# Twelve of 32 paths read out by ScalarE, four of them added by accumulating DMAs, and batch 0 brought in before the normalisation is known

### Which function is being tuned?

```python
# layer 0, x is (4, 256, 56, 56); P = 32 paths, H_DIM = 4
y = einsum('bchw,kc->bkhw', x, w1) + b1;  y = relu(bn(y))
y = grouped_conv3x3(y, w2, groups=32) + b2;  y = relu(bn(y))
y = einsum('bphxy,pch->bpcxy', y.reshape(B, 32, 4, H, W), w3) + b3
y = relu(bn_paths(y))              # (4, 32, 256, 56, 56), never stored
s = sum(y, axis=1) + x
x = bn(s)                          # needs mean and variance of all of s
# layer 1, per batch, N = 3136
q, k, v = Wq x, Wk x, Wv x
out = gamma * softmax(q^T k) v + x
```

### Which lines change?

ScalarE takes 12 of the 32 paths and VectorE 20. Of ScalarE's 12 outputs of a chunk, numbers 0, 3, 6 and 9 are added to the chunk's copy of x in SBUF by accumulating DMAs that GpSimd issues, each after the one before it has landed. GpSimd adds the other eight to each other (seven additions) and then adds the copy of x (an eighth). A buffer that a DMA reads is free for ScalarE when that DMA has landed. The ring stays at four buffers. The first chunk is still added up by VectorE alone.

After the paths, batch 0's s is loaded into a tile that lies clear of what the paths use: six chunks before the last sums are finished, the seventh right after its own sum. It is normalised, split and spilled by chunks of 448 with a ring of three. Only t is projected before the first scores; batch 0's v is loaded from the spill and computed between the first scores, as for the later batches.

```diff
-N_ACT = 10
+N_ACT = 12
+BY_DMA = (0, 3, 6, 9)
+BY_POOL = [k for k in range(N_ACT) if k not in BY_DMA]
...
 # GpSimd, one chunk
                 for k in range(N_ACT):
                     pool.wait_ge(act_read, n * N_ACT + k + 1)
-                    if k:
-                        pool.wait_ge(pool_added, ACTRING + n * N_ACT + k)
-                    pool.tensor_tensor(sums[b][:, :, :],
-                                       act_out[(b * N_ACT + k) % ACTRING][:, :, :],
-                                       (sums[b] if k else x_again[b % 2])[:, :, :],
-                                       ALU.add).then_inc(pool_added, 1)
+                    out_k = act_out[k % ACTRING][:, :, :]
+                    if k in BY_DMA:
+                        at = BY_DMA.index(k)
+                        if at:
+                            pool.wait_ge(x_acc[b % 2], ACC * m + 16 * at)
+                        pool.dma_start(x_again[b % 2][:, :, :], out_k, accum_op=ALU.add)\
+                            .then_inc(x_acc[b % 2], 16)
+                    elif k != BY_POOL[0]:
+                        at = BY_POOL.index(k) - 1
+                        if at:
+                            pool.wait_ge(pool_added, n * P_ADDS + at)
+                        pool.tensor_tensor(acc, out_k,
+                                           acc if at else act_out[BY_POOL[0] % ACTRING][:, :, :],
+                                           ALU.add).then_inc(pool_added, 1)
+                pool.wait_ge(x_acc[b % 2], ACC * (m + 1))
+                pool.wait_ge(pool_added, n * P_ADDS + P_ADDS - 1)
+                pool.tensor_tensor(acc, acc, x_again[b % 2][:, :, :], ALU.add).then_inc(pool_added, 1)
...
 # ScalarE, before it overwrites a buffer
-                    act.wait_ge(pool_added, n * N_ACT + k + 1)
+                    if user in BY_DMA:
...
+                            act.wait_ge(x_acc[i], ACC * m + 16 * (BY_DMA.index(user) + 1))
+                    else:
+                        act.wait_ge(pool_added, c * P_ADDS + max(1, BY_POOL.index(user)))
...
 # SyncE: batch 0 brought in
+            for j in range(NCH - 1):
+                load_first(j)
             for b in range(BATCH):
                 finish(NCH - 1, b, sums_after(NALL - BATCH + b + 1, N_DVE - 1), False)
+                if b == 1:
+                    sp.wait_ge(s_stored[0], 16 + 16 * NCH)
+                    load_first(NCH - 1)
...
 # TensorE: the projections before the first scores (was: t and v, for pieces of two chunks)
+            for j in range(NCH):
+                pe.wait_ge(xp_split, j + 1)
+                for h in range(HALVES):
...
+                        pairs += [(at_hi[:, k, o], xh), (at_hi[:, k, o], xl), (at_lo[:, k, o], xh)]
+                    products(ps[:, u % SRING, 0:CHUNK], pairs).then_inc(proj_done, 1)
...
-            scores_of(0, None)
+            scores_of(0, -1)
```

More of the change, by code:

```diff
@@ L48 @@
 ALONE = PATHS - HALF_DVE
+LEAD = ALONE - N_DVE
+EXTRA = 1
 ACTRING = 4
+BY_DMA = (0, 3, 6, 9)
+BY_POOL = [k for k in range(N_ACT) if k not in BY_DMA]
+P_ADDS = len(BY_POOL)
+ACC = 16 * len(BY_DMA)
 SUMS = 4
@@ L82 @@
 ONE = 1
[L84 to L87, removed]
+XP_RING = 3
+USLACK = SRING - 1
 def row_items(row):
@@ L107, in period_items @@
             row, at = (m - 2, d + N_DVE - SHIFT) if d < SHIFT else (m - 1, d - SHIFT)
+            if m == 1 and d < SHIFT:
+                row, at = 0, d - SHIFT
+            if row == 0:
+                at += LEAD
             d += 1
@@ L116, in sums_after @@
     if isinstance(row, int) and row == 0:
-        return N_DVE - ALONE + at + 1
+        return EXTRA + at + 1
     if isinstance(row, int) and row == NALL:
-        return row * N_DVE + at // 2 + 1
-    return row * N_DVE + at + 1
+        return EXTRA + ALONE + (row - 1) * N_DVE + at // 2 + 1
+    return EXTRA + ALONE + (row - 1) * N_DVE + at + 1
 def slot_user(m, pos):
@@ L253, in conv_attention_kernel @@
     p_sum = place("p_sum", [PART, CHUNK])
+    o_at = cursor[0]
     o_buf = place("o_buf", [PART, HALVES, CHUNK])
@@ L260, in conv_attention_kernel @@
     assert max(l0_end, l1_end) <= nc.sbuf_usable_end, (l0_end, l1_end, nc.sbuf_usable_end)
[L262 to L267, removed]
+    xp_f = place("xp_f", [PART, NCH, HALVES, CHUNK], at=pad_at[1])
+    xp_at = pad_at[1] + NCH * wide
+    xp_hi = [place(f"xp_hi{i}", [PART, HALVES, CHUNK], F32R, at=at)
+             for i, at in enumerate((xp_at, xp_at + 2 * wide, o_at))]
+    xp_lo = [place(f"xp_lo{i}", [PART, HALVES, CHUNK], F32R, at=at)
+             for i, at in enumerate((xp_at + wide, xp_at + 3 * wide, xn_hi_at))]
+    assert xp_at + 4 * wide <= xv_at
     ps = nc.alloc_psum_tensor("ps", [PART, 8, 512], F32)
@@ L298, in conv_attention_kernel @@
                             taps_lo[:, t:t + w]))
[L300 to L329, removed]
     taps_made = sem("taps_made")
@@ L379, in conv_attention_kernel @@
     x_again_in = [sem(f"x_again_in{i}") for i in range(2)]
+    x_acc = [sem(f"x_acc{i}") for i in range(2)]
     z_act_done = sem("z_act_done")
@@ L396, in conv_attention_kernel @@
     proj_lo = sem("proj_lo")
-    xp_spilled = [sem(f"xp_spilled{i}") for i in range(2)]
+    xp_spilled = [sem(f"xp_spilled{i}") for i in range(XP_RING)]
     xn_loaded = sem("xn_loaded")
@@ L549, in _ @@
             load_x(0, 2)
-            sp.wait_ge(pool_added, ACTRING + N_ACT + 1)
+            sp.wait_ge(pool_added, 2 * P_ADDS)
             load_x(0, 3)
@@ L565, in _, with load_first @@
                     finish(j, b, sums_after(j * BATCH + b + 1, N_DVE - 1), True)
+            def load_first(j):
+                sp.dma_start(xp_f[:, j], s_spill[:, :, j * CHUNK:(j + 1) * CHUNK])\
+                  .then_inc(xp_loaded[j // (NCH - 1)], 16)
+            for b in range(BATCH):
+                sp.wait_ge(staged_in[b], 16 * 3 * BLOCKS * NCH)
+            sp.wait_ge(s_stored[0], 16 * NCH)
+            for j in range(NCH - 1):
+                load_first(j)
             for b in range(BATCH):
                 finish(NCH - 1, b, sums_after(NALL - BATCH + b + 1, N_DVE - 1), False)
+                if b == 1:
+                    sp.wait_ge(s_stored[0], 16 + 16 * NCH)
+                    load_first(NCH - 1)
             for i in range(SUMS):
@@ L622, in load_residual @@
                   .then_inc(xr_loaded, 16)
-            def spill_piece(q):
-                sp.wait_ge(xp_split, q + 1)
-                w = PIECES[q]
+            load_residual(0)
+            for j in range(NCH):
+                sp.wait_ge(xp_split, j + 1)
                 for t, spill in ((xp_hi, hi_spill), (xp_lo, lo_spill)):
[L629 to L644, removed]
+                    sp.dma_start(spill[:, :, j * CHUNK:(j + 1) * CHUNK],
+                                 t[j % XP_RING][:, :, :].bitcast(F32))\
+                      .then_inc(xp_spilled[j % XP_RING], 16)
+                if 2 <= j < 2 + XP_RING:
+                    sp.wait_ge(xp_spilled[j - 2], 2 * 16)
+                    if j < 4:
+                        load_query(0, SKIPPED + j - 2)
+                    if j >= 3:
+                        load_values(0, j - 3)
+            for i in range(XP_RING):
+                sp.wait_ge(xp_spilled[i], 2 * 16 * ((NCH - 1 - i) // XP_RING + 1))
             sp.dma_start(xn[:, :, :], s_spill[:, :, NCH * CHUNK:(NCH + 1) * CHUNK])\
               .then_inc(xn_loaded, 16)
+            for q in range(2, VGROUPS):
+                load_values(0, q)
             for b in range(BATCH):
@@ L683, in _ @@
         def _(pool):
-            for free, n in ((pool_added, ACTRING + N_ACT), (sum_added, ONE), (out_added, ONE)):
+            for free, n in ((pool_added, P_ADDS), (sum_added, ONE), (out_added, ONE)):
                 pool.sem_inc(free, n)
@@ L725, in sum_chunk @@
                 pool.wait_ge(x_again_in[b % 2], (j * 2 + b // 2 + 1) * 16)
+                m, acc = j * 2 + b // 2 - (b % 2 == 0), sums[b][:, :, :]
                 for k in range(N_ACT):
                     pool.wait_ge(act_read, n * N_ACT + k + 1)
-                    if k:
-                        pool.wait_ge(pool_added, ACTRING + n * N_ACT + k)
-                    pool.tensor_tensor(sums[b][:, :, :],
-                                       act_out[(b * N_ACT + k) % ACTRING][:, :, :],
-                                       (sums[b] if k else x_again[b % 2])[:, :, :],
-                                       ALU.add).then_inc(pool_added, 1)
[L735 to L739, removed]
+                    out_k = act_out[k % ACTRING][:, :, :]
[15 more added lines that the diff above has]
+                pool.tensor_tensor(acc, acc, x_again[b % 2][:, :, :], ALU.add).then_inc(pool_added, 1)
+            for n in range(1, NALL):
+                sum_chunk(n // BATCH, n % BATCH)
             def add_residual(g):
@@ L856, in relu_chunk @@
                     act.wait_ge(z_act_done, n * N_ACT + k + 1)
-                    act.wait_ge(pool_added, n * N_ACT + k + 1)
```

(145 more changed lines are left out.)

17 lines of the change are left out of this document (8 added, 9 removed).

### Where does the old version spend its time?

How to read it: one execution, slowest core, us unless ns; L and a number is a source line. 1 busy time by engine, 2 the same in 40 slices (tenths; PEclk the granted TensorE clock), 3 DMA queues, 4 the chain that set the end, 5 groups by cost and what they waited for, 6 DMA issues and landing times.

```text
span 2991.7 us, 47074 instructions
## 1 busy us (share of the span) xinstructions
PE 2769.1 (93%) x12817; PEld 2341.4 (78%) x12817; DVE 2269.2 (76%) x3380; ACT 1695.2 (57%) x3114; POOL 1476.3 (49%) x1005
## 2 busy tenths in 40 slices
PE   6996688888888699999999999999999999999997
PEld 3885455556665589899889999989898888899996
DVE  3416799999999668777867787776877776677777
ACT  4314455555553456666656666655666665666665
POOL 3000799999996024444524445451444443344445
PEclk9998798888887799999999999999999999999998
DMA  6000222222221401111241111133111124000000
GB/s 191 0 0 0 63 59 71 73 76 66 73 77 34 178 32 62 53 45 43 80 148 50 44 55 62 43 115 102 62 43 55 43 69 139 28 26 25 25 25 19
DMA packets 120961, 183.48 MB, mean 61 GB/s; under 512 B 22498, under 2 KB 110882, under 8 KB 120866
## 3 DMA queue, kind: packets, MB, share of 16 engines
q1 hardware_dynamic: 120866, 182.32, 19.4%
HBM read 111.57 MB, written 51.38 MB: 54 GB/s over the span
## 4 chain that ended last, share of the span: by engine, by line
PE 74%; issue 11%; DVE 9%; ACT 2%; POOL 1%; DMA 1%; SPq 1%; DVEq 1%; POOLq 0%; ACTq 0%
PE ps L1332 73%; DVE buf L1140 5%; DVE p_lo L1213 1%; POOL buf L730 1%; DVE p_f L1280 1%; DMA x_ring<-in_x 1%; ACT path_w L830 1%; DMA xq_lo<-lo_spill 1%; SPq L485 0%; PE ps L1567 0%; DVEq L1129 0%; ACT y_raw L813 0%; PE ps L1418 0%; DVE y_hi L981 0%; DVE y_lo L1077 0%
## 5 line engine op out<-in xcount | busy, mean ns | idle before, releaser
L757 POOL TENSOR_TENSOR p_sum<-p_f,p_sum 128x448 f32<-128x448 f32 (+1 forms) x644 | 761.2, 1182 | 677.6 <-DVE p_lo L1213 675.3
L1332 PE MATMUL ps<-staged,path_w 98*128 98x448 f32 x1792 | 557.9, 452 | 110.4 <-DVE buf L1140 82.2
L1140 DVE SCALAR_TENSOR_TENSOR buf<-ps,buf 128x896 f32<-128x896 f32 x625 | 631.6, 1083 | 17.1 <-PE ps L1332 13.0
L1206 DVE TENSOR_TENSOR row_max<-ps,row_max 128x448 f32<-128x448 f32 (+1 forms) x644 | 399.4, 620 | 310.5 <-ACT scores L905 309.9
L1332 PEld LDWEIGHTS ps<-staged,path_w 98*128 98x128 f32 x1792 | 372.7, 229 | 295.3 <-DVE buf L1140 237.7
L932 ACT ACTIVATE p_hi<-p_f 128x448 fp32r<-128x448 f32 (+1 forms) x700 | 404.0, 577 | 335.3 <-PE ps L1332 330.3
L1213 DVE TENSOR_TENSOR p_lo<-p_f,p_hi 128x448 fp32r<-128x448 f32 (+1 forms) x700 | 545.1, 779 | 2.7 <-ACT p_hi L932 0.9
L1332 PE MATMUL ps<-p_hi,v_hi 128*128 128x448 f32 (+1 forms) x1400 | 524.4, 375 | 17.5 <-DVE p_lo L1213 17.1
L730 POOL TENSOR_TENSOR buf<-buf,buf 128x896 f32<-128x896 f32 x243 | 513.1, 2112 | 33.9 <-ACT buf L859 14.4
L1332 PE MATMUL ps<-xq_hi,t_hi 128*128 (+3 forms) x1400 | 528.3, 377 | 0.9 <-DVE v_lo L1178 0.9
L1332 PE MATMUL ps<-p_lo,v_hi 128*128 128x448 f32 (+1 forms) x1400 | 514.0, 367 | 0.0
(11 more groups left out here) (178 smaller groups left out, 2763.9 us busy)
## 6 DMA issues: line engine op xcount, KB each, us to landing
xq_hi<-hi_spill SPq DMA_DIRECT2D x43, 448.0 KB, 4.0
xq_lo<-lo_spill SPq DMA_DIRECT2D x43, 448.0 KB, 4.6
x_ring<-in_x SPq DMA_DIRECT2D x28, 448.0 KB, 4.3
staged<-y_hi SPq DMA_DIRECT2D x224, 56.0 KB, 1.9
x_again<-in_x SPq DMA_DIRECT2D x28, 448.0 KB, 3.5
s_spill<-buf SPq DMA_DIRECT2D x28, 448.0 KB, 3.2
x_res<-s_spill SPq DMA_DIRECT2D x28, 448.0 KB, 4.2
out<-o_buf SPq DMA_DIRECT2D x28, 448.0 KB, 2.9
```

What stands on the lines that cost most here:

```text
L757: pool.tensor_tensor(p_sum[0:m, :], p_f[0:m, i % FRING], (p_f[0:m, 0] if i == 1 else p_sum[0:m, :]), ALU.add)\
L1140: dve.scalar_tensor_tensor(acc, ps[:, s:s + 2, 0:CHUNK], 0.0, acc if i or like else x_again[0][:, :, :], ALU.max, ALU.add).then_inc(dve_re ...
L1206: dve.tensor_tensor(row_max[0:m, :], ps[0:m, i % SRING, 0:CHUNK], scores[0:m, 0] if i == 1 else row_max[0:m, :], ALU.max)\
L1332: return nc.tensor.matmul(out, lhsT, rhs, start=start, stop=stop)
```

### What were the times without the change?

| what | value |
|---|---|
| median of 3 runs | 2990.94 us (2990.79 to 2994.1) |
| the profiled execution: its own time, and its span | 2993.52 us, 2991.7 us |
| busy over the span: TensorE, VectorE, ScalarE, GpSimd | 2769.1, 2269.2, 1695.2, 1476.3 us |
| first and last start of GpSimd's additions of x in the paths stage | 345.6, 928.0 us |
| first load of batch 0 after the statistics | 993.79 us |
| TensorE's granted clock, 590 to 950 us and 994 to 1082 us | 0.85 and 0.89 of full speed |

### What did the forecast say?

VectorE bounded the paths before; GpSimd's additions and issues plus waits were to set the new chunk at 21.2 us. 2990.9 - 30 (paths) - 15 (batch 0) = 2946 us, range 2915 to 3015 us.

### Did it help?

The kernel now needs 1.4% more time.

The changed kernel takes 3036.15 us (median of 4 runs, 3031.33 to 3039.75), the kernel before beside it 2991.88 us. The ratio is 1.0141, with a 95% interval of 1.0128 to 1.0154: 44 us lost where 45 us were expected to be gained.

What follows compares the result with a forecast made beforehand.

Steps and rivals of the forecast that it cites:

- VectorE bounds the paths stage: Paths stage before the change: VectorE never rests, 1.01 us a path, 22.3 us a chunk; with 20 paths it needs 20.3 us.
- GpSimd's work in a chunk: Paths stage: eight additions at 2.11 us, 16.9 us, plus four DMA issues estimated at 1 us each, about 21 us.
- the waits for the DMAs are mostly hidden: Paths stage: some waiting for landings is hidden behind additions, so a chunk takes 21.2 us after about 21 us of GpSimd work.
- up to the last path addition: Paths stage: a chunk takes 1.1 us less than before, over 27 chunks 30 us gained.
- a plain load of 448 KB: Paths stage: a plain load lands after 3.5 us, and an accumulating DMA of the same size hardly sooner.
- The named way to the other side: Paths stage: landings of 5 us or more, 24.5 us a chunk, 59 us more, less 15: 3035 us; slower overall had chance 0.22.
- The batch 0 part: Behind the paths: early load, smaller pieces and v moved between the scores shrink the stretch by about 15 us.
- The first projection: Batch 0 behind the paths: its start falls from 10.5 us after the load is issued to about 3 us.
- The projections: Batch 0: t alone for seven chunks, limited by VectorE's splitting, takes about 22 us.
- The scores with v among them: Batch 0's first scores: with the v products between them about 48 us, where they and the maximum took 34 us.

### Why was the prediction wrong?

**What decided.** The accumulating DMAs cost more than the two paths taken from VectorE brought. With them left out (and with them four of ScalarE's twelve outputs), and nothing else changed, the kernel took 2940.2 us, a ratio of 0.982 to the kernel before; with them it took 3036.2 us, a ratio of 1.014. Between the two stands a kernel that issued the same four DMAs in each chunk, but from a tile that nobody writes, so that they held none of ScalarE's buffers, and in which, in 20 of 27 chunks, each DMA waited only for the one before the last: its ratio was 0.9988. So at least 46 of the 96 us are waits for the DMAs to land. Since the other seven chunks still had such waits, an estimate from the traces is 57 us of waits, and 35 us in which GpSimd, by its issues, its slower additions and small waits, stays behind the 20.5 us of VectorE's chunk; the rest is not explained.

**That VectorE bounds the paths stage, at about 1.01 us a path: right.** It was busy for 356 of 360 us before. With 20 paths for it and the DMAs left out a chunk took 20.5 us, against 22.3 us before and a forecast of 20.3.

**GpSimd's work in a chunk, forecast at 16.9 us for eight additions and 1 us for each of four issues: right in its sum.** A chunk read in detail, from 806 to 830 us, is 20.9 us without its waits. The issue itself holds GpSimd's next instruction back by 0.6 us, and the addition behind it takes 2.39 us instead of 2.11, so 0.9 us in all. That leaves GpSimd and not VectorE to set the chunk, only 1.4 us under the 22.3 us that VectorE needed before; and where the waits for landings were largely taken away, a chunk still took 21.8 us.

**That the waits for the DMAs are mostly hidden and cost 0.2 us a chunk: wrong, and this is the step that failed.** GpSimd waited 2.63 us for the first landing in the chunk read in detail, and as long in the mean of 15 chunks (39.2 us); another wait, of 0.44 us, stands ahead of the third issue. A chunk took 23.9 us in the middle of the stage, not 21.2, and some 26 us in each of three at its start. That made +48.6 us up to the last path addition, where -30 was forecast.

Two things were missed. One is the size of the landing that counts. The forecast took the 3.5 us of a plain load of 448 KB from HBM. The accumulating DMAs landed 4.6 us after their issue (median of 108), and the first of a chunk, beside which SyncE issues its own transfers, after 5.0 us. The other is where it falls. GpSimd has one short addition (2.4 us) between the first DMA and the second, which must wait for the first; and the same landing frees the buffer that ScalarE needs for output 4, on which GpSimd's next addition depends. The second issue came 5.6 us after the first, 2.6 us of it waiting; with a landing 1.5 us sooner an estimate is 1.1 us of waiting, so the place alone would have broken the forecast of 0.2 us too.

Taking away only ScalarE's wait left the time at a ratio of 1.0156; letting each DMA in 20 of 27 chunks wait only for the one before the last left it at 1.0142; both together gave 0.9988. Issuing the first DMA of a chunk two additions sooner, with both locks kept, gave 1.0072. The trace's totals pointed elsewhere: ScalarE waited longest for the DMAs (133.8 us in 15 chunks), and that wait alone was worth nothing.

**The named way to the other side was the one that came.** It was that an accumulating DMA takes 5 us or more, that GpSimd waits for the first before the second while ScalarE waits for its buffers, that a chunk takes 24.5 us and the kernel 3035 us. The first landing of a chunk took 5.0 us, the chunk 23.9 us and the kernel 3036 us. That its 3035 us came out to a microsecond is partly luck: up to the last path addition it had 59 us where 48.6 were measured, and behind it -15 where it was -4.8 (11.4 us gained, 6.6 lost), and the two misses cancel. It was given as a lesser chance, and the range, which ended at 3015 us, left it out. The forecast's own figures would have allowed a better weighing: 1 us of issue and one addition of 2.1 us don't cover a landing of 3.5 us or more. How much more it would be, no row then showed.

**The batch 0 part, forecast at -15 us: right in kind, too large.** It was worth 11.4 us in the trace up to the attention's first maximum, and with the paths put back to ten outputs added by GpSimd the kernel took 2987.9 us against 2997.7, 10 us less. The first projection starts 3.3 us after the statistics are ready (3 forecast; before, 10.5 us after the load of batch 0 was issued). The projections take 25.6 us where 22 were forecast, with a wait of 7.2 us for a spill to land in the middle of them. The scores with v among them took 46.1 us to the maximum, and v's last products another 2.6 us behind it, together near the 48 forecast.

**Left open.** Behind the first maximum the profiled run is 6.6 us longer than before. About 1.2 us are the v products behind the maximum, and 3.7 us lie behind the last maximum of the attention (61.0 us before, 64.7 now). The stretch is as long with the paths of before (1918.1 us, against 1917.6), but 1912.1 us with the DMAs left out, so neither half of the change explains it alone. A ring of more than four buffers, which would loosen the hold on ScalarE, was not tried.

The Trainium skill (DMA: Bandwidth & Descriptors, section "SWDGE vs HWDGE vs iDMA") says that adding per element during a DMA is to be had only from GpSimd. The trace agrees in so far as the 108 accumulating DMAs all ran on a software queue of GpSimd's; no run here tried another issuer. The Trainium skill (DMA: Bandwidth & Descriptors, section "Anatomy of one DMA — SWDGE (gpsimd) path") gives a fit of 2.0 us plus the bytes over 436e3, which for 448 KB (458,752 bytes) would be 3.05 us, an estimate from that page. The accumulating DMAs here landed after 4.6 us in the median, the last two of a chunk after 4.2 us; where the two differ, the measurement decides.

### What carries over to other kernels?

Before work is moved to a DMA, lay its landing beside the work that stands between two issues that depend on each other, and beside the ring whose buffer it reads: here one addition of 2.4 us stood against 5 us. A landing can close two locks at once, as here, and then opening one of them shows nothing; a total of waits (133.8 us of ScalarE's) doesn't say what removing it brings, so open both together before you judge the cause. And count what the issues take on the engine that is to be relieved: four issues at 0.9 us took nearly the time of the two additions of 2.1 us that they saved.

### What was not expected of the hardware?

- An accumulating DMA issued by GpSimd takes 0.87 us in its timeline, its next instruction starts 0.6 us after the issue, and the addition behind it takes 2.39 us instead of 2.11. An issue into a second tile while the DMA before it was still under way took 1.19 us; one into the same tile 6.2 us after the DMA before it took 0.86.
- Accumulating from SBUF into SBUF, 448 KB landed 4.6 us after the issue in the median over the stage. The first two DMAs of a chunk, beside which SyncE issues its loads and stores, took 5.0 and 5.1 us, the last two 4.2 us (17 chunks). The DMA share from 590 to 950 us was 0.65 with the accumulating DMAs, 0.24 without.
- TensorE's granted clock in the paths stage differed from kernel to kernel: 0.85 of full speed before, 0.79 after the change and 0.85 when ScalarE no longer waited for the DMAs (590 to 950 us), and full speed from 450 to 900 us without the DMAs, where TensorE was busy for 383 of 450 us (392 before the change, 379 behind it). At 0.79 and at 0.85 the chunk was the same, 23.9 and 23.8 us, so the lower clock didn't cause the loss.
